# Attention scores through PSUM: two-bank units for the row maxima, one head at a time for the exponentials

## The chip, the cores and the metric

The kernel runs on one core of one Trainium2 chip. The metric is the device time of the whole program in microseconds. The changed kernel is compared with the kernel before on the same chip.

## The reference

A transformer block on x of 4 batches, 512 tokens and 128 features, all fp32:

```python
x = x + attn(layernorm(x))     # 16 heads of 8 features; q and k with rotary embedding; k, v from a 64-wide latent
#   scores = q k^T / sqrt(8); a key is allowed where its page (key // 32) <= the page of the query
#   attn = softmax(scores) v, then a 128x128 output projection
x = x + ffn(layernorm(x))      # gate: softmax over 8 experts, top 2 of (score + bias)
#   per chosen expert: (silu(x w1) * (x w3)) w2, 128 -> 352 -> 128, summed over the two experts
```

## The kernel before, in words

There is one instruction stream for each engine, written out by hand, and semaphores between them. q and k are split into three bf16 parts each and stacked in SBUF (`q_stack`, `k_stack`: 72 rows of parts, 16 rows that carry the page mask, 3 rows that carry the softmax shift), so that one bf16 matmul gives masked scores of fp32 quality.

**Maxima.** For batch b, `max_unit(b, n)` (TensorE, line 1001) makes scores with queries on the partitions and keys along the row, and `maximum(b, n)` (VectorE, line 693) reduces them over the keys. A unit fills one PSUM bank of `ps_a` (two banks, taken in turn): one head of 512 or 384 keys, two heads of 256, or four of 128. That is NMU = 44 units for a batch. A unit may be written once the unit two before it has been read (`max_read`). When all 44 are read, VectorE splits the 64 maxima of each partition into three bf16 parts (`split_maxima`), TensorE transposes them (line 1012), and SyncE sends them through DRAM into the shift rows of `q_stack` (`load_shift`).

**Exponentials.** After that, the scores are made again with keys on the partitions and the shift included (`scores`, line 1023), ScalarE takes the exponential (`exponentials`, line 545) into `prob`, and `values` (line 1035) multiplies with v and a column of ones. A batch has NG = 16 steps g: four groups of HG = 4 heads, and in each group the four key blocks kt = g % 4, with 512, 384, 256 and 128 queries. In a step the four heads go as two pairs; a pair has two banks of `ps_b` (four banks) and one ScalarE instruction of up to 1024 columns. A pair may be written once the exponential of two pairs before, that is the same pair of the step before, is done.

**Order of the work.** `pass_order` gives the order for TensorE and VectorE over the 16 steps of a pass. TensorE's step g is: a maximum unit, the side stages that have place g, a pair of scores, a maximum unit, a pair of scores, perhaps a third unit, and then the values of step g-1 (perhaps a fourth unit). `MAX_PER_STEP = (4, 3, 2, 2)` units go with the four key blocks. Units run AHEAD = 8 before the pass: a pass over attention batch b-1 finishes the maxima of batch b, and its last 8 units are the first of batch b+1.

The passes in order: first all 44 maxima of batch 0 and 8 of batch 1 with nothing beside them; then the loop body twice (attention of batches 0 and 1); then a pass with the routing of batch 0 woven in (`ROUTE_FIRST`, attention of batch 2, maxima of batch 3); then a pass without maxima, with the routing of batches 1 and 2 (`ROUTE_REST`, attention of batch 3); then the routing of batch 3, the expert blocks (40 of 128 rows) and the sums.

**Side work of a loop body.** It prepares batch b+1: x is transposed (step 0), four projections go to `ps_m` (steps 1 to 4), VectorE multiplies with the rotary tables (line 685), GpSimd and ScalarE split the result into bf16 parts (lines 418 to 431 and 517, 521; ScalarE's casts of q stand after the exponentials of steps 3 and 4, those of k after steps 5 and 6). SyncE's queue then holds, in this order: the heads of group 0 to DRAM (line 314, needs ScalarE's copy of line 538 after the exponentials of step 4), the q parts to DRAM (288), the q stack from DRAM (295), the heads of group 1 (the copy after step 8), the k parts (288), the k stack (298), the shift. TensorE waits for the stack (`stack_loaded`) just before the first unit of batch b+1, at the very end of step 12.

**Side work of the last two passes.** The routing stages of a batch (output projection, residual, second norm, transpose, gate logits, choice of experts, ranks, places) stand at fixed steps in TensorE's, VectorE's and ScalarE's streams; GpSimd sends the rows by 8 indirect DMAs for each batch (line 457) and computes the batch's standard deviation between them (line 452).

## Time and profile before

| | |
|---|---|
| time, median of 3 runs | 519.57 us (518.80 to 519.72) |
| span of the profiled execution | 518.7 us |
| PE, DVE, ACT, POOL busy | 313.9, 238.8, 157.3, 117.7 us |
| maxima, DVE (line 693) | 176 instructions, 108.4 us |
| exponentials, ACT (line 545) | 128 instructions, 85.0 us |

The profile gives no device time of its own for the profiled execution beside its span; the span lies 0.1 us below the fastest run shown. PE is TensorE, DVE VectorE, ACT ScalarE, POOL GpSimd, SP SyncE. PEclk is the granted TensorE clock: 1.00 is 2.4 GHz, 0.50 is 1.2 GHz. A mean duration of a group mixes both clocks unless its window lies in one.

### The profile page before, as it was taken

Reading aid. Unit: us, or ns where it says so; the run is one execution under the profiler, and the core shown is the slowest. Engines: PE = TensorE matmul, PEld = TensorE weight load, DVE = VectorE, ACT = ScalarE, POOL = GpSimd, SP = SyncE. Lnnn points to the kernel's source line nnn. Section 1 sums busy time; section 2 is a strip of 40 time slices with the busy share of each in tenths; the row PEclk is TensorE's granted clock in tenths of the full one; section 3 lists DMA queues with packets and bytes.
Section 4 is the critical chain, followed back from the end, with each engine's and each line's share of the span. In section 5 each row is a group of like instructions: output and inputs, shape, how many; then the busy total and the mean of one; then the engine's idle time right before and its main releaser. Section 6 shows DMA issues by size and latency. Waiting matters only on the chain.

```text
span 518.7 us, 7264 instructions
## 1 busy us (share of the span) xinstructions
PE 313.9 (61%) x1814; PEld 163.1 (31%) x1815; DVE 238.8 (46%) x674; ACT 157.3 (30%) x338; POOL 117.7 (23%) x123
## 2 busy tenths in 40 slices
PE   0741000078799609991488768875311999999960
PEld 0320000011234303440123323232211677777740
DVE  2330021079857506772288784725671233334324
ACT  0110001000048405571155446742001454454420
POOL 2050003500006100320000042151523143343340
PEclk9976555555579957996578869875555899999995
DMA  5110122523101341132320013922103111111108
GB/s 137 38 39 23 39 85 104 118 102 102 43 0 61 123 103 51 51 130 82 71 78 21 21 34 98 334 96 65 43 21 81 39 51 56 51 51 56 47 0 243
DMA packets 33960, 38.75 MB, mean 75 GB/s; under 512 B 4842, under 2 KB 28980, under 8 KB 33351
## 3 DMA queue, kind: packets, MB, share of 16 engines
q1 hardware_dynamic: 30032, 33.09, 22.3%
q0 software_dynamic: 2304, 4.22, 2.5%
q10 hardware_dynamic: 1602, 1.18, 1.0%
q8 instruction: 10, 0.16, 0.1%
q14 instruction: 12, 0.09, 0.1%
HBM read 25.68 MB, written 13.91 MB: 76 GB/s over the span
## 4 chain that ended last, share of the span: by engine, by line
PE 44%; DMA 20%; SPq 15%; DVE 12%; issue 4%; ACT 2%; POOL 1%; another core or an unknown queue 0%; POOLq 0%; ACTq 0%; DVEq 0%
DMA parts_dram<-parts 10%; PE ps_b L1161 10%; SPq L277 9%; PE ps_a L1001 8%; PE ps_o L1035 7%; PE ps_b L1023 6%; PE ps_m L1178 5%; DVE negmax L693 5%; DMA stack<-parts_dram 5%; SPq L283 3%; PE ps_a L1170 3%; DVE stack L769 2%; PE ps_m L978 1%; DMA stack<-heads_dram 1%; POOL rows_dram L457 1%
## 5 line engine op out<-in xcount | busy, mean ns | idle before, releaser
L1001 PE MATMUL ps_a<-stack 88*128 (+4 forms) x256 | 81.4, 376 | 116.6 <-DMA stack<-parts_dram 100.3
L693 DVE TENSOR_REDUCE negmax<-ps_a 128x1 f32<-128x512 f32 (+3 forms) x176 | 108.4, 640 | 91.0 <-PE ps_a L1001 87.4
L545 ACT ACTIVATE work<-ps_b 128x1024 f32<-128x1024 f32 (+3 forms) x128 | 85.0, 704 | 107.3 <-PE ps_b L1023 97.2
L1001 PEld LDWEIGHTS ps_a<-stack 88*128 88x128 bf16 (+1 forms) x256 | 23.8, 105 | 178.7 <-issue 128.1
L1023 PE MATMUL ps_b<-stack 91*128 (+4 forms) x256 | 63.8, 343 | 2.9 <-ACT work L545 1.7
L1161 PE MATMUL ps_b<-stack,work 128*128 x160 | 57.4, 483 | 1.9 <-issue 1.7
L1035 PE MATMUL ps_o<-work,v_aug 128*32 128x128 f32 (+3 forms) x512 | 56.5, 521 | 1.0 <-ACT work L545 1.0
L489 POOL DMA_INDIRECT y_dram<-work x40 | 39.1, 978 | 69.8 <-DVE work L911 34.6
L457 POOL DMA_INDIRECT rows_dram<-parts,place x32 | 31.4, 983 | 72.6 <-DVE parts L838 64.1
L418 POOL TENSOR_TENSOR split_area<-split_area 128x512 f32<-128x512 f32 x8 | 10.2, 1275 | 118.4 <-DVE split_area L685 118.1
L917 DVE TENSOR_TENSOR work<-ps_b,work 128x352 f32<-128x352 f32 x40 | 21.0, 525 | 32.5 <-ACT work L605 31.6
L1023 PEld LDWEIGHTS ps_b<-stack 91*128 (+1 forms) x256 | 25.4, 109 | 32.2 <-issue 15.0
L1178 PE MATMUL ps_m<-stack,work 128*128 (+1 forms) x240 | 33.6, 276 | 0.7 <-DVE work L922 0.6
L1161 PEld LDWEIGHTS ps_b<-stack,work 128*128 128x128 f32 x160 | 28.3, 197 | 13.2 <-issue 5.0
L605 ACT ACTIVATE work<-ps_b 128x352 f32<-128x352 f32 x40 | 18.6, 464 | 42.5 <-PE ps_b L1161 25.6
L1178 PEld LDWEIGHTS ps_m<-stack,work 128*128 128x128 f32 (+1 forms) x240 | 29.9, 191 | 1.3 <-issue 1.3
L643 DVE BATCH_NORM_STATS2 stats<-x_sb 128x6 f32<-128x128 f32 x16 | 3.5, 280 | 46.5 <-DMA x_sb<-L_attn_x 46.5
L517 ACT CAST parts<-split_area 128x512 bf16<-128x512 f32 x8 | 4.9, 616 | 65.2 <-POOL split_area L418 52.3
L911 DVE COPY work<-work 128x1 uint32<-128x1 uint32 x40 | 6.1, 153 | 38.5 <-DMA y_dram<-work 29.4
L1149 PE MATMUL ps_o<-eye,work 128*128 128x128 f32 x40 | 11.7, 292 | 17.5 <-DMA work<-rows_dram 17.5
L1170 PE MATMUL ps_a<-eye,work 128*128 128x128 f32 (+1 forms) x120 | 19.9, 274 | 0.1
L599 ACT COPY work<-ps_o 128x128 f32<-128x128 f32 x40 | 10.6, 266 | 30.5 <-PE ps_o L1149 27.3
(129 smaller groups left out, 313.5 us busy)
## 6 DMA issues: line engine op xcount, KB each, us to landing
stack<-parts_dram SPq DMA_DIRECT2D x24, 384.0 KB
heads_dram<-heads_sb SPq DMA_DIRECT2D x16, 256.0 KB
parts_dram<-parts SPq DMA_DIRECT2D x8, 384.0 KB, 12.2
stack<-L_ffn_w SPq DMA_DIRECT2D x2, 1408.0 KB
work<-rows_dram SPq DMA_DIRECT2D x40, 64.5 KB
stack<-heads_dram SPq DMA_DIRECT2D x8, 256.0 KB, 3.5
stack<-y_dram SPq DMA_DIRECT2D x8, 256.0 KB, 4.5
stack<-c_krows SPq DMA_DIRECT2D x4, 304.0 KB
```

Source lines behind the costliest of these rows:

```text
L277: sp.dma_start(q_stack[MASK_ROW:SHIFT_ROW, b, :].rearrange("p (h t) -> p h t", h=H), c_qrows.unsqueeze(1).to_broadcast([NPAGE, H, T])).the ...
L457: nc.gpsimd.indirect_dma_start(out=rows_dram, out_offset=bass.IndirectOffsetOnAxis(ap=place[:, k, j:j + 1], axis=0), in_=rows[:, k, j, :], ...
L489: nc.gpsimd.indirect_dma_start(out=y_dram, out_offset=bass.IndirectOffsetOnAxis(ap=where[:, k, :], axis=0), in_=y_rows[:, k, :], in_offset ...
L545: nc.scalar.activation(prob[:, g % 2, 2 * j:2 * j + 2, 0:n], ps_b2[:, j, :, 0:n], ACT.Exp, scale=SCALE).then_inc(exp_done, 1)
L693: nc.vector.tensor_reduce(m3[:, qt, h:h + nh], ps_a[:, n % 2, 0:nh * keys].rearrange("p (a k) -> p a k", a=nh), AXX, ALU.max, negate=True) ...
L917: nc.vector.tensor_tensor(hid[:, k % 2, :], ps_b[:, 2 * (k % 2) + 1, 0:HID], gate[:, k % 2, :], ALU.mult).then_inc(hid_done, 1)
L1001: last = nc.tensor.matmul(ps_a[:, n % 2, a * keys:(a + 1) * keys], qs(b, h0 + a, qt * P, P, SHIFT_ROW), ks(b, h0 + a, 0, keys, SHIFT_ROW), ...
L1023: last = nc.tensor.matmul(ps_b2[:, j, a, 0:T - kt * P], ks(b, h, kt * P, P, ROWS), qs(b, h, kt * P, T - kt * P, ROWS), start=True, stop=True)
L1035: last = nc.tensor.matmul(ps_o[a * AUG:(a + 1) * AUG, kt * P:T], v_aug[:, kt, HG * hg + a, :], prob[:, g % 2, a, 0:T - kt * P], start=kt = ...
L1161: last = nc.tensor.matmul(ps_b[:, 2 * (k % 2) + w, 0:HID], blkT[:, k % 2, :], w13[w][:, ds(e, 1), :], start=True, stop=True)
L1170: last = nc.tensor.transpose(ps_a[0:nj, k % 2, j * P:(j + 1) * P], hid[:, k % 2, j0:j0 + nj], eye[:])
L1178: last = nc.tensor.matmul(ps_m[:, 0:E], hidT[0:nj, k % 2, j * P:(j + 1) * P], w2_sb[0:nj, ds(e, 1), j, :], start=(j == 0), stop=(j == 2))
```

## The change

PSUM's six banks of the two tiles are divided the other way. `ps_a` gets four banks: a maximum unit is now two banks (two heads of 512 or 384 keys, four of 256, eight of 128), 22 units for a batch, one `tensor_reduce` of up to 1024 scores for each. `ps_b` gets two banks: scores and exponentials go head by head, and a head's scores may be written once the exponential of two heads before is done. So there are 256 ScalarE exponentials of up to 512 columns in place of 128 of up to 1024. The matmuls are the same ones in number and shape. AHEAD is 4 of the new units; the units per step are (2, 2, 1, 1, 2, 1, 1, 1), a second unit standing between the second and third head. With that, the first unit of batch b+1 and its wait for the stack move from the end of step 12 into its middle: two heads' scores of step 12 and the values of step 11 now come behind it.

At the start the projections of batches 0 and 1 use `ps_a`, so the wait for their readers (`rope_read`) now stands before the first maximum unit. In the expert blocks the two up-projections go to `ps_a` and the transposed product to `ps_b`; what is double buffered stays double buffered.

```diff
-MAX_UNITS = ([(3, h, 1) for h in range(H)] + [(2, h, 1) for h in range(H)]
-             + [(1, h, 2) for h in range(0, H, 2)] + [(0, h, 4) for h in range(0, H, 4)])
+MAX_UNITS = ([(3, h, 2) for h in range(0, H, 2)] + [(2, h, 2) for h in range(0, H, 2)]
+             + [(1, h, 4) for h in range(0, H, 4)] + [(0, h, 8) for h in range(0, H, 8)])
...
-NPAIR = 2 * NG
+NEXP = HG * NG
...
-        ps_a = ps("ps_a", [P, 2, T])
-        ps_b = ps("ps_b", [P, 4, T])
+        ps_a = ps("ps_a", [P, 2, 2, T])
+        ps_b = ps("ps_b", [P, 2, T])
...
-                for j in range(2):
-                    act.wait_ge(scores_ready, b * NPAIR + 2 * g + j + 1)
-                    nc.scalar.activation(prob[:, g % 2, 2 * j:2 * j + 2, 0:n], ps_b2[:, j, :, 0:n], ACT.Exp,
+                for j in range(HG):
+                    act.wait_ge(scores_ready, b * NEXP + HG * g + j + 1)
+                    nc.scalar.activation(prob[:, g % 2, j, 0:n], ps_b[:, j % 2, 0:n], ACT.Exp,
...
-                nc.vector.tensor_reduce(m3[:, qt, h:h + nh],
-                                        ps_a[:, n % 2, 0:nh * keys].rearrange("p (a k) -> p a k", a=nh),
+                nc.vector.tensor_reduce(m3[:, qt, h:h + nh].rearrange("p (w a) -> p w a", w=2),
+                                        ps_a[:, n % 2, :, 0:per * keys].rearrange("p w (a k) -> p w a k", a=per),
...
-                u = 2 * g + j
-                pe.wait_ge(exp_done, b * NPAIR + max(u - 1, 0) + GRANT)
-                for a in range(2):
-                    h = HG * hg + 2 * j + a
-                    last = nc.tensor.matmul(ps_b2[:, j, a, 0:T - kt * P], ks(b, h, kt * P, P, ROWS),
-                                            qs(b, h, kt * P, T - kt * P, ROWS), start=True, stop=True)
-                last.then_inc(scores_ready, 1)
+                u, h = HG * g + j, HG * hg + j
+                pe.wait_ge(exp_done, b * NEXP + max(u - 1, 0) + GRANT)
+                nc.tensor.matmul(ps_b[:, j % 2, 0:T - kt * P], ks(b, h, kt * P, P, ROWS),
+                                 qs(b, h, kt * P, T - kt * P, ROWS), start=True, stop=True).then_inc(scores_ready, 1)
...
+            pe.wait_ge(rope_read, 4 * 2)
             for n in range(NMU):
                 max_unit(0, n)
             transpose_shift(0)
-            pe.wait_ge(rope_read, 4 * 2)
...
-AHEAD = 8
-MAX_PER_STEP = (4, 3, 2, 2)
-assert NHG * sum(MAX_PER_STEP) == NMU
+AHEAD = 4
+MAX_PER_STEP = (2, 2, 1, 1, 2, 1, 1, 1)
+assert 2 * sum(MAX_PER_STEP) == NMU
...
-        left = MAX_PER_STEP[g % QT] if maxima else 0
+        left = MAX_PER_STEP[g % len(MAX_PER_STEP)] if maxima else 0
...
-        for j in range(2):
-            order.append(("scores", 2 * g + j))
-            if left > 1 + j:
+        for j in range(HG):
+            order.append(("scores", HG * g + j))
+            if j == 1 and left > 1:
                 maximum()
         if g:
             order.append(("values", g - 1))
-        if left > 3:
-            maximum()
```

## Rows read from the trace of the kernel before

**Rows 1.** The page: the span, and the chain that ended last, by engine.

```profile
span 518.7 us, 7264 instructions
PE 44%; DMA 20%; SPq 15%; DVE 12%; issue 4%; ACT 2%; POOL 1%; another core or an unknown queue 0%; POOLq 0%; ACTq 0%; DVEq 0%
```

**Rows 2.** Stages: stretch, its length, busy time of five engines, PEclk, DMA share, GB/s.

```profile
105.00:142.00 37.00, 30.19 (x76) 7.07 (x77) 33.26 (x57) 0.00 (x0) 0.00 (x0) 0.50 0.28 79
142.00:150.00 8.00, 7.53 (x21) 3.06 (x19) 4.30 (x7) 3.31 (x4) 0.00 (x0) 0.51 0.00 0
150.00:177.00 27.00, 26.34 (x205) 11.82 (x203) 20.12 (x34) 18.74 (x32) 11.31 (x11) 1.00 0.21 75
177.00:194.00 17.00, 0.00 (x0) 0.00 (x0) 0.93 (x5) 0.49 (x2) 0.00 (x0) 0.60 0.40 100
194.00:201.00 7.00, 6.80 (x24) 2.22 (x24) 3.70 (x7) 2.19 (x3) 0.00 (x0) 0.50 0.16 48
...
236.00:253.00 17.00, 0.00 (x0) 0.00 (x0) 0.84 (x4) 0.39 (x1) 0.00 (x0) 0.57 0.40 97
...
262.00:316.00 54.00, 42.57 (x296) 17.12 (x293) 41.29 (x114) 24.08 (x38) 9.63 (x10) 0.78 0.13 42
```

**Rows 3.** Groups by line and shape: count, busy us, mean ns, idle before.

```profile
L693 DVE TENSOR_REDUCE negmax<-ps_a 128x1 f32<-128x512 f32 x64 | 42.0, 688 | 73.1 <-PE ps_a L1001 72.0
L693 DVE TENSOR_REDUCE negmax<-ps_a 128x1 f32<-128x384 f32 x64 | 34.5, 555 | 9.3 <-PE ps_a L1001 8.4
L545 ACT ACTIVATE work<-ps_b 128x1024 f32<-128x1024 f32 x32 | 31.4, 1022 | 17.4 <-PE ps_b L1023 14.8 <-remote 2.6
L545 ACT ACTIVATE work<-ps_b 128x512 f32<-128x512 f32 x32 | 17.6, 595 | 23.3 <-PE ps_b L1023 18.0 <-issue 4.9
L545 ACT ACTIVATE work<-ps_b 128x256 f32<-128x256 f32 x32 | 11.1, 382 | 13.6 <-PE ps_b L1023 11.6 <-PE ps_o L1035 1.8
```

**Rows 4.** TensorE's score matmuls of the first loop body, 150 to 176 us.

```profile
L1023 PE MATMUL ps_b<-stack 91*128 x45 | 10.0, 298 | 0.0
```

**Rows 5.** Timeline of TensorE: start, us, instructions, idle before.

```profile
161.24 1.06 PE L1035 MATMUL ps_o<-work,v_aug 128*32 128x512 f32 x8
162.24 0.34 PE L1001 MATMUL ps_a<-stack 88*128 x1
287.51 0.60 PE L1023 MATMUL ps_b<-stack 91*128 91x512 bf16 x2
```

**Rows 6.** Timeline of ScalarE and TensorE where scores wait for an exponential.

```profile
332.50 1.94 ACT L545 ACTIVATE work<-ps_b 128x1024 f32<-128x1024 f32 x2 [2.24 <-PE ps_b L1023]
...
333.58 0.50 PE L1023 MATMUL ps_b<-stack 91*128 91x384 bf16 x2 [0.39 <-ACT work L545]
```

**Rows 7.** Timeline of SyncE's queue, batch 1's k stack and the first loop body.

```profile
124.05 1.15 SPq L298 DMA_DIRECT2D stack<-parts_dram  x3
...
164.69 2.88 SPq L295 DMA_DIRECT2D stack<-parts_dram  x3
168.53 0.37 SPq L314 DMA_DIRECT2D heads_dram<-heads_sb  x1
169.16 0.38 SPq L288 DMA_DIRECT2D parts_dram<-parts  x1
184.35 1.43 SPq L298 DMA_DIRECT2D stack<-parts_dram  x3
```

**Rows 8.** Timeline of TensorE, first loop body, from the wait for the stack on.

```profile
194.20 1.01 PE L1001 MATMUL ps_a<-stack 88*128 x2 [17.49 <-DMA stack<-parts_dram]
```

**Rows 9.** TensorE's maximum units of the pass with batch 0's routing, 262 to 316 us.

```profile
L1001 PE MATMUL ps_a<-stack 88*128 88x384 bf16 (+3 forms) x56 | 15.7, 346 | 9.3 <-DVE negmax L693 9.2
```

**Rows 10.** TensorE's score matmuls of the pass without maxima, 316 to 357 us.

```profile
L1023 PE MATMUL ps_b<-stack 91*128 91x512 bf16 (+3 forms) x64 | 14.6, 340 | 2.9 <-ACT work L545 1.7 <-issue 1.1
```

**Rows 11.** Timeline of TensorE in the same pass: its waits for routing.

```profile
331.45 0.20 PE L1109 MATMUL ps_m<-taken,count 128*128 128x8 bf16 x2 [1.04 <-DVE taken L815]
...
347.11 0.66 PE L1094 MATMUL ps_m<-eye,rope 128*128 128x128 f32 x4 [2.31 <-DVE rope L789]
```

More of the change, by code:

```diff
@@ L611, in copy_hidT @@
                 nj = HJ[2][1]
-                nc.scalar.copy(hidT[:, k % 2, 0:2 * P], ps_a[:, k % 2, 0:2 * P]).then_inc(hidT_copied, 1)
-                nc.scalar.copy(hidT[0:nj, k % 2, 2 * P:3 * P], ps_a[0:nj, k % 2, 2 * P:3 * P]).then_inc(hidT_copied, 1)
+                nc.scalar.copy(hidT[:, k % 2, 0:2 * P], ps_b[:, k % 2, 0:2 * P]).then_inc(hidT_copied, 1)
+                nc.scalar.copy(hidT[0:nj, k % 2, 2 * P:3 * P], ps_b[0:nj, k % 2, 2 * P:3 * P]).then_inc(hidT_copied, 1)
             def step(n, k, last=NBLK):
@@ L717, in _ @@
             for i in range(4):
-                rotate(0, i, ps_b[:, i])
+                rotate(0, i, ps_a4[:, i])
             norm_stats(1)
@@ L725, in _ @@
             for i in range(4):
-                rotate(1, i, ps_b[:, i])
+                rotate(1, i, ps_a4[:, i])
             for n in range(NMU):
@@ L999, in max_unit @@
                     pe.wait_ge(max_read, b * NMU + n - 1)
+                per = nh // 2
                 for a in range(nh):
-                    last = nc.tensor.matmul(ps_a[:, n % 2, a * keys:(a + 1) * keys], qs(b, h0 + a, qt * P, P, SHIFT_ROW),
+                    c = a % per * keys
+                    last = nc.tensor.matmul(ps_a[:, n % 2, a // per, c:c + keys], qs(b, h0 + a, qt * P, P, SHIFT_ROW),
                                             ks(b, h0 + a, 0, keys, SHIFT_ROW), start=True, stop=True)
@@ L1041, in _ @@
                 for i in range(4):
-                    project(b, i, ps_b[:, i])
+                    project(b, i, ps_a4[:, i])
                 project_v(b)
@@ L1067, in _ @@
                     elif what == "scores":
-                        scores(b - 1, n // 2, n % 2)
+                        scores(b - 1, n // HG, n % HG)
                     elif what == "values":
@@ L1121, in _ @@
                 elif what == "scores":
-                    scores(NB - 2, n // 2, n % 2)
+                    scores(NB - 2, n // HG, n % HG)
                 elif what == "values":
@@ L1130, in _ @@
                 if what == "scores":
-                    scores(NB - 1, n // 2, n % 2)
+                    scores(NB - 1, n // HG, n % HG)
                 elif what == "values":
@@ L1160, in up @@
                 for w in range(2):
-                    last = nc.tensor.matmul(ps_b[:, 2 * (k % 2) + w, 0:HID], blkT[:, k % 2, :], w13[w][:, ds(e, 1), :],
+                    last = nc.tensor.matmul(ps_a[:, k % 2, w, 0:HID], blkT[:, k % 2, :], w13[w][:, ds(e, 1), :],
                                             start=True, stop=True)
@@ L1169, in turn_hid @@
                 for j, (j0, nj) in enumerate(HJ):
-                    last = nc.tensor.transpose(ps_a[0:nj, k % 2, j * P:(j + 1) * P], hid[:, k % 2, j0:j0 + nj], eye[:])
+                    last = nc.tensor.transpose(ps_b[0:nj, k % 2, j * P:(j + 1) * P], hid[:, k % 2, j0:j0 + nj], eye[:])
                 last.then_inc(hidT_ps, 1)
```

10 lines of the change are left out of this document (5 added, 5 removed).

## The prediction

> **What bounds the kernel now.** I began with the page's chain, then the stages, and then went into each stage's timeline to see which wait ends last there. The chain is shared by many [rows 1]: TensorE has 44%, transfers and SyncE's queue 35%, VectorE only 12%. So a cheaper maximum is worth nothing by itself; it depends on the stage [rows 2]:
>
> - 105 to 142 us, 44 + 8 units with nothing beside them: VectorE is busy 33.3 of 37 us. It sets the pace.
> - 142 to 177 us, the first body up to its wait: TensorE is busy 26.3 of 27 us once its clock is at 2.4 GHz. It sets the pace, VectorE (20.1) and ScalarE (18.7) have room.
> - 177 to 194 us: all engines stand. TensorE waits 17.5 us for the k stack of the next batch [rows 8]. The second body has the same hole at 236 to 253 us.
> - 262 to 316 us: VectorE is busy 41.3 of 54 us, maxima and routing in one stream; TensorE stands 9.2 us because a unit was not yet read [rows 9].
> - 316 to 357 us: no maxima. TensorE and ScalarE go hand in hand, with waits for routing [rows 11].
>
> What the hole means decides the bodies. The q stack is issued at 164.69, the k parts at 169.16, the k stack at 184.35, and TensorE goes on at 194.20 [rows 7, 8]. The k parts stand in the same queue behind the q stack, so I take their landing from the q stack's issue: the k stack follows that by 19.7 us. Whatever delays the q stack delays the end of the hole; what happens later in steps 5 to 12 falls into the hole and costs nothing.
>
> **The maxima.** A reduction of 512 takes 688 ns, one of 384 takes 555 [rows 3]: 1.04 ns an element and 156 ns for the instruction. The trace has none over two banks; I take 1.22 us for 1024 and 0.955 for 768. The bounds: no saving (1.38) and all of the 156 ns. At the start 22 units replace 44 and save 22 x 0.156 = 3.4 us; the first now needs two matmuls before VectorE starts (+0.43 at 1.2 GHz). But batch 1's units cannot start before its stack: issued at 124.05, and by the body's row 9.85 us later (184.35 to 194.20), that is at 133.9 [rows 7, 8]. The split of batch 0 would end at 131.8, so the wait eats part: unit 0 of batch 1 starts 1.7 us earlier, and four units in place of eight save 4 x 0.156 = 0.6 more. Startup: **-2.2 us**. The wait for `rope_read` moved ahead of the units ends long before the stack lands (no cost: VectorE, which does the rotations, stands idle for 72 us in all before units of 512, nearly all of it before a stack [rows 3]; uncovered, it would cost what the rotations are late).
>
> **The exponentials.** An instruction of 1024 takes 1022 ns, 512: 595, 256: 382 [rows 3], so 0.83 ns a column and some 170 to 180 ns each; for 384 I take 488 and for 128, which no row shows, 275. Two in a row overlap by 0.10 (two of 1022 end after 1.94) [rows 6]. ScalarE has room for that. What counts is the loop of two one-bank buffers. Today no score matmul of 150 to 176 us waits at all [rows 4], since a pair's buffer was freed a whole step before. In the new order head 2 of a step waits for head 0's exponential of the same step, and head 3 for head 1's; the exponential starts only when the matmul has drained. TensorE has nothing else to do there, because the values of step g-1 stand behind head 3.
>
> With s for the streaming of one head's scores, L for the drain and T for one exponential: from head 0's start, head 3 can start after s + L + (T - 0.10) + T + about 0.10 (the hand-off; row 6 has under 0.1). Without waits it would start after 3s. So TensorE loses **L + 2T - 2s** a step. Two matmuls of 512 take 0.60 and one of 384 takes 0.34 at 2.4 GHz [rows 5]: s = 0.21 for 512, L = 0.18. The loss is 0.95, 0.84, 0.73, 0.62 us for the four key blocks, 3.1 for a group of heads. A second unit (steps 0, 1 and 4 of eight) fills 0.3 to 0.4 of it. At 1.2 GHz s doubles and the loss is some 0.5 a step. Bounds: zero, if something I don't see fills the gap, and the sum as it stands.
>
> *Bodies, up to the q stack.* It hangs on ScalarE's copy of group 0 and its cast after step 4. Steps 0 to 3 lose 0.53 + 0.42 + 0.73 + 0.62 = 2.3 us and step 4 a little on ScalarE: **+2.4 for each body, +4.8**. Between steps 4 and 8 the k parts fall back by 2 us more; I price that at nothing, because they land behind the q stack anyway (if they did not, +2 a body).
>
> *Bodies, behind the hole.* Two heads' scores of step 12 and the values of step 11 are now behind the wait, on a TensorE at 1.2 GHz [rows 2]: 2 x 0.43 us of scores, and values of 128 queries, a quarter of those of 512 that take 1.00 us at the full clock [rows 5], so 0.5: 1.4 us. Steps 13 to 15 lose 0.5 + 0.5 + 0.6 = 1.6. **+3.0 for each body, +6.0**, from +1.4 to +4 (all of it at the low clock).
>
> *Pass with batch 0's routing.* The 16 steps would lose 10 us at 2.4 GHz, about 8 with the stretches at half the clock. Against that, two units are now four banks deep: TensorE can go on into the next step while VectorE does the choice of experts or the places, and most of the 9.2 us of waits go [rows 9]; the row of maxima is 18 x 0.156 = 2.8 us shorter, though only part lies on the path. Written out step by step, the maxima end 2 us earlier and the last values 1.5 us earlier: **-1.5**, from -4 to +3.
>
> *Pass without maxima.* No second unit fills the gap. Up to the ranks at step 8 (331.45 today, after 1.04 us of wait [rows 11]) the eight steps lose 6.3; of that the waits that are there today hide 2.8: this 1.04 and most of the 1.7 us for exponentials [rows 10]. Ranks come 3.5 later. From there GpSimd's eight sends and the second norm hang, which end the wait at 347.11 [rows 11]; they move along. TensorE's own way there loses five steps more, some 0.6 each, 3.1, and the 2.31 us wait absorbs most: it reaches that point 0.9 after the norm, 4.4 later than today. Steps 13 to 15 add 2.1. **+6.5**, from +3 to +9.
>
> *The expert blocks.* Same buffers in depth, same instructions: **0**.
>
> **The clock.** Cold stretches end today after stretches in which TensorE had no gap: it was busy 6.8 of 7 us from 194 and 7.5 of 8 us from 142 before the clock rose; in 105 to 142, busy 30.2 of 37 us, it never rose [rows 2]. The loop of two buffers puts gaps into just these stretches. I take **+2 us** for a later rise in some of them, between 0 and +12: with the clock low a step's matmuls cost about 1.5 us more. The Trainium skill ("TensorE: Matmul & The Clock Gate", section "A second HAM failure mode: psum-queue depth-cycling") warns of this form: cycling through PSUM banks makes the engine idle between groups so often that its clock goes up and down. By it the upper end would be the case; by the two full stretches above, the lower half.
>
> **Sum:** -2.2 + 4.8 + 6.0 - 1.5 + 6.5 + 0 + 2 = +15.6 us. The profiled span is 518.7 [rows 1] and its sum 534.3; the median of the runs lies 0.9 above that span, so I say **535 us**.
>
> **The rivals.**
>
> 1. *The clock stays low* for most of the attention passes. For: 105 to 142 above, and the pass at 262 to 316, which has a mean of 0.78 with TensorE busy 42.6 of 54 us. Against: the bodies' projections are long matmuls without gaps. Eight more steps at the low clock than the +2 has, at 1.5 us: +12, near 547.
> 2. *The hole's end does not move* (the transfer hides the loss): were the k stack's landing set by the queue alone and not by step 4, the +4.8 is gone: near 530. Against: the q parts wait for GpSimd and ScalarE, not for the queue.
> 3. *Faster.* TensorE's loss in the loop of two buffers is nearly nothing, because exponentials keep up with single heads and the maximum matmuls fill in. Place: heads 2 and 3 of each step. Then startup -2.2, routing pass -4 (waits gone, no loss), and only the moved work behind the hole, +2.8: near 516. It decides if the loss is under 0.1 us a step in place of 0.6 to 0.95. Against: 2T alone is 0.55 to 1.19, and 2s only 0.1 to 0.4.
> 4. *The change hardly counts*: the loss of the bodies falls into the hole and the last pass waits for routing anyway: +1 to +6, near 523.
>
> **Chances.** Forecast (529 to 542) 0.52; rival 1 0.16; rival 2 0.10 (still slower); rival 3 0.07; rival 4 0.15. The range reaches from 523 to 550, from the middle of rival 4 to past rival 1. A change of 0.2% (1.0 us) is about what this measurement can tell from none: faster 0.07, within 0.2% 0.03 (the edge between rivals 3 and 4), slower 0.90.
>
> **What would show it.** Right: 88 reductions, those of 1024 at about 1.22 us; TensorE's score matmuls idle for ScalarE by 0.3 to 0.6 us, two times a step; TensorE busy in the bodies some 75 to 80% in place of 97; the first hole ending within 0.5 us of today's time and the second some 5 us later; the routing pass no longer than today; the last pass 6 us longer. Wrong: if score matmuls start without waits, or the reduction over two banks costs more than 1.38, or the clock row shows the bodies at 0.5. Most likely to be off are the routing pass and the clock, as both turn on waits that move.

## The result: 4.4% slower

| | before | after |
|---|---|---|
| median of the runs, us | 519.51 (518.80 to 519.72, 4 runs) | 546.64 (540.93 to 556.74, 4 runs) |
| profiled execution: its own time and span, us | span 518.7 | 540.93, span 539.1 |
| ratio, 95% interval | | 1.0435 [1.0401, 1.0469] |

The four times of the changed kernel are 540.93, 551.40, 541.89 and 556.74; here and in every ratio below, executions more than 1.5% above the fastest of their kernel are left out, so this ratio rests on the two lower ones and is smaller than the medians alone would give. By it the changed kernel takes 542 us. The forecast is compared below, stage by stage, with the profiled execution of 540.93 us.

The page of the kernel after: the span, the busy time of the engines, the granted clock in 40 slices, and the chain that ended last.

```profile
span 539.1 us, 7348 instructions
PE 328.6 (61%) x1814; PEld 163.7 (30%) x1815; DVE 228.6 (42%) x586; ACT 171.3 (32%) x466; POOL 117.4 (22%) x123
...
PEclk9967555555699656988559985859655799999995
...
PE 44%; DMA 22%; SPq 15%; DVE 6%; issue 4%; ACT 4%; POOL 3%; ACTq 0%; POOLq 0%; DVEq 0%
```

VectorE's share of the chain has halved against [rows 1] (12% to 6%) and ScalarE's has doubled (2% to 4%). The maxima did become cheaper, and the kernel is slower all the same.

Where the 20.5 us went is read by stages. The bounds are events of the trace: the first score matmul of each pass (S0), the first matmul after the wait for the k stack, and the last values matmul. Microseconds, with the mean granted clock in brackets:

| stage | before | after | difference | forecast |
|---|---|---|---|---|
| start to the first S0 | 142.67 | 141.27 | -1.40 | -2.2 |
| body 1, S0 to the stack | 51.53 (0.80) | 52.65 (0.82) | +1.12 | +2.4 |
| body 1, behind the hole | 10.45 (0.67) | 16.40 (0.50) | +5.95 | +3.0 |
| body 2, S0 to the stack | 48.99 (0.85) | 51.99 (0.86) | +3.00 | +2.4 |
| body 2, behind the hole | 8.90 (0.70) | 15.55 (0.50) | +6.65 | +3.0 |
| pass with batch 0's routing | 53.45 (0.78) | 53.39 (0.82) | -0.06 | -1.5 |
| pass without maxima | 40.72 (0.81) | 46.34 (0.76) | +5.62 | +6.5 |
| the rest | 161.88 | 161.47 | -0.41 | 0 |
| the clock, wherever | | | in the rows above | +2 |
| sum | 518.60 | 539.05 | +20.5 | +15.6 |

Stages of the kernel after (the columns of [rows 2]): the startup, the first body, its hole, what is behind the hole, the same behind the second hole, the routing pass and the pass without maxima.

```profile
105.00:129.00 24.00, 20.52 (x64) 5.52 (x64) 22.25 (x21) 0.00 (x0) 0.00 (x0) 0.50 0.30 94
...
141.00:178.00 37.00, 33.01 (x209) 13.27 (x207) 20.67 (x21) 22.68 (x56) 11.27 (x11) 0.94 0.16 59
178.00:194.00 16.00, 0.73 (x4) 0.30 (x3) 2.07 (x5) 1.08 (x2) 0.00 (x0) 0.55 0.41 95
194.00:210.00 16.00, 14.88 (x69) 4.66 (x69) 5.39 (x6) 6.29 (x16) 0.61 (x1) 0.50 0.08 25
...
262.30:277.80 15.50, 14.37 (x66) 4.11 (x67) 5.10 (x5) 6.29 (x16) 0.56 (x1) 0.50 0.08 23
277.80:331.20 53.40, 42.65 (x283) 15.91 (x281) 39.00 (x95) 26.47 (x69) 9.02 (x10) 0.82 0.13 42
331.20:378.00 46.80, 39.51 (x250) 14.78 (x246) 20.22 (x97) 27.93 (x73) 10.51 (x11) 0.76 0.45 138
```

The rows to look at are those from 194.00 and from 262.30: TensorE busy 14.9 of 16 us and 14.4 of 15.5, and its clock 0.50 for the whole of both. Its busy share is high because the same matmuls take longer at 1.2 GHz. Before, the clock was back at 2.4 GHz 6.8 us after the first hole (201.0 against 194.20) and 5.4 us after the second; now it comes back after 16.4 us (210.3 against 193.91) and after 23.1.

Groups by line and shape in the kernel after, VectorE's reductions and ScalarE's exponentials; they answer to [rows 3].

```profile
L693 DVE TENSOR_REDUCE negmax<-ps_a 128x2 f32<-128x1024 f32 x32 | 38.5, 1224 | 80.3 <-PE ps_a L1003 80.2
L693 DVE TENSOR_REDUCE negmax<-ps_a 128x2 f32<-128x768 f32 x32 | 30.3, 958 | 27.2 <-PE ps_a L1003 26.9
...
L545 ACT ACTIVATE work<-ps_b 128x512 f32<-128x512 f32 x64 | 34.7, 596 | 47.5 <-PE ps_b L1023 47.1
L545 ACT ACTIVATE work<-ps_b 128x384 f32<-128x384 f32 x64 | 28.1, 490 | 15.3 <-PE ps_b L1023 15.1
...
L545 ACT ACTIVATE work<-ps_b 128x128 f32<-128x128 f32 x64 | 15.1, 276 | 22.2 <-PE ps_b L1023 22.2
```

Every price that [rows 3] lacked came out within 4 ns: 1.224 and 0.958 us for the reductions over two banks (1.22 and 0.955 taken), 490 and 276 ns for the exponentials (488 and 275 taken).

TensorE's timeline in the first body of the kernel after, steps 5 and 6 (start, us, instructions, idle before).

```profile
159.61 0.49 PE L1023 MATMUL ps_b<-stack 91*128 x2
160.63 0.72 PE L1023 MATMUL ps_b<-stack 91*128 x2 [0.53 <-ACT work L545]
161.28 1.07 PE L1034 MATMUL ps_o<-work,v_aug 128*32 128x512 f32 x8
162.28 0.50 PE L1003 MATMUL ps_a<-stack 88*128 x2
162.62 0.38 PE L1023 MATMUL ps_b<-stack 91*128 x2
163.48 0.56 PE L1023 MATMUL ps_b<-stack 91*128 x2 [0.48 <-ACT work L545]
```

Heads 0 and 1 go in one piece; head 2 then waits 0.53 us, and the pair of heads 2 and 3 takes 0.72 in place of 0.49, since head 3 waits inside its record. So the step loses 0.53 + 0.23 = 0.76 us where the formula gave 0.84, and the next one (256 queries) 0.48 + 0.18 = 0.66 where it gave 0.73. In [rows 4] no score matmul waited.

The same view behind the first hole, at 1.2 GHz; its first line answers to [rows 8].

```profile
193.91 1.01 PE L1003 MATMUL ps_a<-stack 88*128 x2 [15.24 <-DMA stack<-parts_dram]
194.72 1.06 PE L1023 MATMUL ps_b<-stack 91*128 x2
195.71 0.66 PE L1034 MATMUL ps_o<-work,v_aug 128*32 128x128 f32 x8
...
198.56 0.88 PE L1023 MATMUL ps_b<-stack 91*128 x2 [0.38 <-ACT work L545]
199.37 1.94 PE L1034 MATMUL ps_o<-work,v_aug 128*32 128x512 f32 x8
...
203.07 0.67 PE L1023 MATMUL ps_b<-stack 91*128 x2 [0.37 <-ACT work L545]
...
206.73 0.53 PE L1023 MATMUL ps_b<-stack 91*128 x2 [0.37 <-ACT work L545]
```

The lines at 194.72 and 195.71 are the work that now stands behind the wait. Between 194 and 210 us TensorE idles only three times, 1.1 us in all. The eight values matmuls of 512 take 1.94 us here and 1.06 at 2.4 GHz [rows 5].

SyncE's queue in the first body of the kernel after, beside [rows 7].

```profile
163.87 2.89 SPq L295 DMA_DIRECT2D stack<-parts_dram  x3
170.44 0.37 SPq L314 DMA_DIRECT2D heads_dram<-heads_sb  x1
171.07 0.39 SPq L288 DMA_DIRECT2D parts_dram<-parts  x1
183.73 1.43 SPq L298 DMA_DIRECT2D stack<-parts_dram  x3
```

The last k parts went out 7.2 us behind the q stack (before: 4.5), yet the k stack followed it by 19.86 us (19.66). The k parts' landing was set by the q stack in front of them, as the forecast took it.

### The profile page after: what moved, and what is told of

Same layout as the page of the kernel before. It is cut to its first block, busy times and chain, and to the rows that moved or that the text cites. A ratio compares the mean times of both kernels' runs of the same rounds, so it can differ in the third digit from the quotient of the medians.

```text
span 539.1 us, 7348 instructions
## 1 busy us (share of the span) xinstructions
PE 328.6 (61%) x1814; PEld 163.7 (30%) x1815; DVE 228.6 (42%) x586; ACT 171.3 (32%) x466; POOL 117.4 (22%) x123
## 3 DMA queue, kind: packets, MB, share of 16 engines
q10 hardware_dynamic: 1602, 1.18, 1.1%
## 4 chain that ended last, share of the span: by engine, by line
PE 44%; DMA 22%; SPq 15%; DVE 6%; issue 4%; ACT 4%; POOL 3%; ACTq 0%; POOLq 0%; DVEq 0%
DMA parts_dram<-parts 14%; PE ps_a L1158 10%; SPq L277 9%; PE ps_o L1034 8%; PE ps_b L1023 8%; PE ps_a L1003 6%; DMA stack<-parts_dram 5%; PE ps_m L1175 5%; ACT work L545 4%; SPq L283 3%; POOL rows_dram L457 3%; PE ps_b L1167 2%; PE ps_m L978 1%; DVE negmax L693 1%; DMA stack<-y_dram 1%
## 5 line engine op out<-in xcount | busy, mean ns | idle before, releaser
L693 DVE TENSOR_REDUCE negmax<-ps_a 128x2 f32<-128x1024 f32 (+3 forms) x88 | 97.4, 1127 | 119.1 <-PE ps_a L1003 118.5
L545 ACT ACTIVATE work<-ps_b 128x512 f32<-128x512 f32 (+3 forms) x256 | 99.0, 436 | 114.3 <-PE ps_b L1023 113.1
L1003 PE MATMUL ps_a<-stack 88*128 (+4 forms) x256 | 68.2, 386 | 103.2 <-DMA stack<-parts_dram 96.3
L1023 PE MATMUL ps_b<-stack 91*128 (+4 forms) x256 | 76.9, 355 | 23.1 <-ACT work L545 21.3
L1003 PEld LDWEIGHTS ps_a<-stack 88*128 88x128 bf16 (+1 forms) x256 | 20.3, 108 | 156.2 <-issue 122.7
L1034 PE MATMUL ps_o<-work,v_aug 128*32 128x128 f32 (+3 forms) x512 | 59.1, 547 | 0.0
L1158 PE MATMUL ps_a<-stack,work 128*128 x160 | 56.7, 478 | 1.8 <-issue 1.7
L917 DVE TENSOR_TENSOR work<-ps_a,work 128x352 f32<-128x352 f32 x40 | 21.0, 525 | 33.1 <-ACT work L605 31.1
L1158 PEld LDWEIGHTS ps_a<-stack,work 128*128 128x128 f32 x160 | 28.2, 196 | 13.1 <-issue 5.0
L605 ACT ACTIVATE work<-ps_a 128x352 f32<-128x352 f32 x40 | 18.5, 463 | 42.1 <-PE ps_a L1158 39.3
L1146 PE MATMUL ps_o<-eye,work 128*128 128x128 f32 x40 | 11.7, 292 | 17.7 <-DMA work<-rows_dram 17.7
## 6 DMA issues: line engine op xcount, KB each, us to landing
parts_dram<-parts SPq DMA_DIRECT2D x8, 384.0 KB, 10.5
```

The lines of the kernel that those rows point to most:

```text
L545: nc.scalar.activation(prob[:, g % 2, j, 0:n], ps_b[:, j % 2, 0:n], ACT.Exp, scale=SCALE).then_inc(exp_done, 1)
L605: nc.scalar.activation(gate[:, k % 2, :], ps_a[:, k % 2, 0, 0:HID], ACT.Silu).then_inc(gate_done, 1)
L693: nc.vector.tensor_reduce(m3[:, qt, h:h + nh].rearrange("p (w a) -> p w a", w=2), ps_a[:, n % 2, :, 0:per * keys].rearrange("p w (a k) -> ...
L917: nc.vector.tensor_tensor(hid[:, k % 2, :], ps_a[:, k % 2, 1, 0:HID], gate[:, k % 2, :], ALU.mult).then_inc(hid_done, 1)
L1003: last = nc.tensor.matmul(ps_a[:, n % 2, a // per, c:c + keys], qs(b, h0 + a, qt * P, P, SHIFT_ROW), ks(b, h0 + a, 0, keys, SHIFT_ROW), st ...
L1023: nc.tensor.matmul(ps_b[:, j % 2, 0:T - kt * P], ks(b, h, kt * P, P, ROWS), qs(b, h, kt * P, T - kt * P, ROWS), start=True, stop=True).the ...
```

## The experiments

Each is timed against the kernel before on the same chip; ratios stand with their 95% interval. "Tails" are the two stretches behind the holes, 16.40 and 15.55 us in the kernel after, 10.45 and 8.90 before. Stages are read from one profiled execution of each kernel, whose own time is given where it lies well off the median.

**1. The exponentials alone, two buffers and four.** The kernel before, its maxima untouched, with the scores and exponentials head by head. The two kernels differ in one number: `DEPTH` is 2 in the first and 4 in the second.

```diff
+DEPTH = 2
...
-                    nc.scalar.activation(prob[:, g % 2, 2 * j:2 * j + 2, 0:n], ps_b2[:, j, :, 0:n], ACT.Exp,
+                    nc.scalar.activation(prob[:, g % 2, j, 0:n], ps_b[:, j % DEPTH, 0:n], ACT.Exp,
...
+                    pe.wait_ge(exp_done, b * NEXP + max(u + 1 - DEPTH, 0) + GRANT)
+                    nc.tensor.matmul(ps_b[:, i % DEPTH, 0:T - kt * P], ks(b, h, kt * P, P, ROWS),
```

> The kernel before with one edit: exponentials and their scores head by head in two one-bank buffers; maxima, AHEAD and the place of the wait for the stack stay as before. Theory (the loop of two buffers carries the slowdown): TensorE loses 0.6 to 0.95 us a step, the bodies' q stack 2 us later each, the part behind the hole 2 to 5 us longer each, the routing pass some 8 us longer as it lacks the four-bank depth, the last pass 5 to 6 us longer: 540 to 550 us. Rival (the two-bank units or the moved wait carry it): at most 523 us.

> As the run with two buffers, but heads take turns in all four one-bank buffers, so that a head's scores wait for the exponential of the same head one step before. 256 exponentials as there. Theory (depth, not the number of exponentials, costs): score matmuls hardly wait in the bodies, only the last pass, where ScalarE has little room, grows by 1 to 3 us: 519 to 524 us. Rival (the 128 extra ScalarE instructions cost): 530 us or more.

Two buffers: 550.33 us (four runs from 536.36 to 554.11, too scattered for a ratio; the lowest is 3.3% above the kernel before, 519.04). Four buffers: 518.76, ratio 0.9999 [0.9967, 1.0032]. TensorE's score matmuls over the whole run, first with two buffers (an execution of 553.62 us), then with four (516.18 us):

```profile
L1024 PE MATMUL ps_b<-stack 91*128 (+4 forms) x256 | 82.2, 382 | 17.3 <-ACT work L546 15.5
```

```profile
L1024 PE MATMUL ps_b<-stack 91*128 (+4 forms) x256 | 63.5, 332 | 1.2 <-ACT work L546 0.8
```

So 128 more exponential instructions cost nothing that can be measured, and two more banks take away the whole loss: ScalarE's time is not the price, the depth is. That the loop of two buffers costs hardly anything (rivals 3 and 4) is out. How much two buffers alone cost, the four scattered runs don't say more exactly than that the lowest is 3.3% up. The tails of the profiled execution are 11.43 and 12.31 us: 1.0 and 3.4 longer than before, where 2 to 5 each were expected.

**2. Something to do between head 1 and head 2.** The kernel after with the values of step g-1 moved from behind head 3 to between heads 1 and 2.

```diff
             order.append(("scores", HG * g + j))
+            if j == 1 and g:
+                order.append(("values", g - 1))
             if j == 1 and left > 1:
                 maximum()
-        if g:
-            order.append(("values", g - 1))
```

> The changed kernel with one edit of order: the values of step g-1 stand between the second and the third head of step g in place of behind the fourth. Their 0.35 to 1.0 us then fill TensorE's wait for the exponential of head 0. Theory (TensorE has nothing to do in the loop): most of the 0.6 to 0.95 us a step comes back, and with it the clock after the holes in part: 518 to 528 us. Rival (ScalarE's chain of exponentials is the limit, whatever TensorE does): 536 us or more.

523.23 us, 1.0034 [0.9991, 1.0076]: nine tenths of the loss are gone with two lines moved. The score matmuls of the kernel after and of this one, over the whole run:

```profile
L1023 PE MATMUL ps_b<-stack 91*128 (+4 forms) x256 | 76.9, 355 | 23.1 <-ACT work L545 21.3
```

```profile
L1023 PE MATMUL ps_b<-stack 91*128 (+4 forms) x256 | 74.0, 351 | 8.3 <-ACT work L545 5.6
```

Waits fall by 15.7 us, yet not all of that was on the path. By stages, this kernel's profiled execution (525.39 us, above its median) against that of the kernel after: tails 11.54 and 11.59 (-4.86, -3.96), bodies up to the stack -1.66 and -1.61, startup -1.18, routing pass -1.41, pass without maxima -1.04. The startup's code is the same in both, so its -1.18 is scatter. In the tails, 0.66 us each is work that is no longer there: the values of step 11 now stand right behind head 1 of step 12, ahead of the wait for the stack. TensorE's idle time falls by only 0.6 us in both together, since the filled tails have waits too, later on. The rest is in the clock (stages of this kernel, its first body and its tails):

```profile
141.00:174.50 33.50, 32.52 (x215) 13.62 (x213) 20.43 (x21) 21.92 (x56) 11.28 (x11) 0.95 0.18 63
191.08:202.62 11.54, 10.46 (x62) 3.74 (x63) 5.33 (x6) 6.31 (x16) 0.61 (x1) 0.81 0.12 35
253.00:264.60 11.60, 11.03 (x58) 3.45 (x59) 5.10 (x5) 5.92 (x16) 0.22 (x1) 0.69 0.10 31
```

It rose 4.3 us after the first hole (195.4 against 191.08) and 7.3 us after the second, not 16.4 and 23.1 us after them.

**3. The wait where it was.** The kernel after with batch b+1's first unit, and so the wait for the stack, back at the end of step 12.

```diff
-            if j == 1 and left > 1:
+            if j == 1 and left > 1 and unit != NMU:
                 maximum()
         if g:
             order.append(("values", g - 1))
+        if left > 1 and g == 12:
+            maximum()
```

> The changed kernel with the first unit of the next batch, and its wait for the stack, put back to the end of step 12, behind all four heads and the values of step 11. Theory: that work (two heads' scores and one product of values, 1.8 us in the changed kernel's trace at the low clock, 193.91+0.8 to 196.3) falls into the hole again: each part behind a hole 1.4 to 2 us shorter than the 16.4 and 15.5 us now, the sum 3 to 4 us: 537 to 538 us. Rival (the moved wait carries most of the 12.6 us by which the two parts grew): 532 us or less.

540.21 us, 1.0418 [1.0380, 1.0455]. The tails are 14.85 and 14.00, 1.55 us shorter each, which is the moved work (1.4 by the forecast). The whole kernel doesn't show the 3.1 us: 537 to 538 us were expected. In the profiled execution the first body up to the stack and the routing pass were 1.5 and 1.8 us longer than in the kernel after, and the end came at the same time. In both the clock differs: in the body it rose 7.0 us after S0 (4.2 in the kernel after), and the routing pass had a mean of 0.69 (0.82). The first tail's stage row:

```profile
194.40:209.20 14.80, 13.67 (x60) 4.64 (x61) 5.58 (x6) 4.62 (x13) 0.61 (x1) 0.50 0.09 27
```

The clock is still at 1.2 GHz throughout: the place of the wait is worth its 1.55 us and doesn't bring the clock back.

**4. Both.** The edits of 2 and 3 together.

> The changed kernel with both edits: values between the second and third head, and the wait for the stack behind step 12. Theory (the two costs add): 3 us less than with the values moved alone, 518 to 521 us, the parts behind the holes 9.5 to 10.5 us. Rival (with the loop filled, the moved wait costs nothing more): as with the values moved alone, 523 us.

522.08 us, 1.0047 [1.0013, 1.0082]. Tails 10.77 and 10.53. Now the 2 x 2 is complete, for the sum of both tails:

| | values behind head 3 | values between |
|---|---|---|
| wait after head 1 of step 12 | 31.95 (after) | 23.13 |
| wait behind step 12 | 28.85 | 21.30 |

Before it was 19.35. The order is worth 7.6 to 8.8 us, the place of the wait 1.8 to 3.1. The two ranges are one difference of 1.3 us: the two values products of step 11, 0.66 us each, leave the tail with either edit alone. The lower left and the lower right cell have the same matmuls in the tails, and of the 7.6 us between them TensorE's idle time makes only 0.5; the other 7.1 are the same matmuls taking longer. The parts behind the holes are 0.3 us at most above the 9.5 to 10.5 that were expected, but for the whole kernel the second adds nothing to the first that can be measured: 1.0047 and 1.0034 lie in one another's interval, as the rival had it.

**5. The clock alone.** The kernel after with TensorE kept at work in the hole: 60 matmuls whose result nobody reads, into a PSUM bank that is free there, ahead of the wait for the stack. This is work added, and nothing of the rest is changed.

```diff
                         if n == 0:
+                            pe.wait_ge(v_copied, b + 2)
+                            for _ in range(60):
+                                nc.tensor.matmul(ps_m[:], qs(b, 0, 0, P, SHIFT_ROW), ks(b, 0, 0, T, SHIFT_ROW),
+                                                 start=True, stop=True)
                             pe.wait_ge(stack_loaded, b * STACK_DMAS + STACK_DMAS)
```

> The changed kernel with 60 extra score-like matmuls of 512 columns into the free tile ps_m ahead of the wait for the stack, in both loop bodies; their result is not used. At the full clock they take 13 us of a hole of 15 to 16 us. Theory (the part behind the hole was underpriced because the clock stays at 0.50 there): clock 1.00 behind the holes, each part 3 to 5 us shorter (16.4 and 15.5 us now), 529 to 535 us. Rival (the moved scores and values and the loop's waits set it, not the clock): parts shorter by under 1 us, 538 us or more.

540.60 us, 1.0376 [1.0335, 1.0418]: the expectation was missed. TensorE's timeline around the first hole:

```profile
179.45 13.12 PE L1064 MATMUL ps_m<-stack 88*128 x60
194.82 0.64 PE L1003 MATMUL ps_a<-stack 88*128 x2 [2.26 <-DMA stack<-parts_dram]
195.32 0.63 PE L1023 MATMUL ps_b<-stack 91*128 x2
195.88 0.59 PE L1034 MATMUL ps_o<-work,v_aug 128*32 128x128 f32 x8
196.40 1.03 PE L1003 MATMUL ps_a<-stack 88*128 x2
```

The first matmuls behind the hole run at 2.4 GHz (two matmuls of a unit in 0.64 us, not in 1.01). From 196.0 the clock is at 1.2 GHz again, 1.2 us behind the hole with its 2.26 us of waiting, and it stays so until 202.8; behind the second hole it was down from 260.9 to 274.5. The tails gained 3.2 and 1.3 us (13.21 and 14.22), and the pass without maxima was 4.9 longer, with a mean clock of 0.63 in place of 0.76. That a full clock at the hole's end keeps itself up here was wrong. That the tails are shorter where the clock is higher is right.

**6. All three.** The filling on top of 4 (order, wait and 60 filling matmuls).

> The changed kernel with values between the heads, the wait behind step 12 and the 60 filling matmuls. Theory (loop filled and clock kept): the parts behind the holes 8 to 9 us, 515 to 518 us, faster than before by 0.3 to 0.8%. Rival (the last pass, with twice the ScalarE instructions and no maxima to hide them, keeps its 4 to 5 us): 519 to 521 us.

521.37 us, 1.0017 [0.9977, 1.0057], just above the rival's 519 to 521. The two tails:

```profile
192.80:202.00 9.20, 8.12 (x61) 3.20 (x61) 5.33 (x6) 4.75 (x13) 0.61 (x1) 1.00 0.13 42
251.70:261.00 9.30, 8.78 (x56) 2.83 (x57) 5.00 (x5) 4.29 (x13) 0.14 (x1) 0.82 0.12 39
```

In the first tail the clock stays at 2.4 GHz, although here too TensorE waited 2.17 us at the hole's end. In the second, after 2.28 us of waiting, it falls 1.5 us behind the hole as in experiment 5, but is back after 3.4 us, where it took 6.8 and 13.6 us there. So the short wait can still cost the clock, and with the values between it returned sooner. (The place of the wait differs from experiment 5 too; these two runs don't separate it from the order.) The tails are 9.12 and 9.39, the level of the kernel before. The interval doesn't separate it from experiment 4.

**7. The filling in the kernel before.** Its tails start cold too [rows 2], so the filling was put into it alone, 60 matmuls.

> The kernel before with the same 60 filling matmuls ahead of its wait for the stack. It has no loop of two buffers, so the clock, once high, should stay high behind the hole. Theory (the clock is worth its share there): the parts behind the holes, 10.5 and 8.9 us, shrink to 7.5 to 8.5: 515 to 517.5 us. Rival (clock worth nothing since ScalarE and VectorE set the pace there): parts unchanged, 519 us.

518.62 us, 1.0017 [0.9993, 1.0041]: no gain, and the tails are 10.45 and 8.68 us, as good as unchanged (in the profiled execution, which at 513.03 us is the fastest of its twelve). The trace shows why it can't settle what the clock is worth (TensorE's first matmul behind the hole):

```profile
192.36 1.01 PE L1001 MATMUL ps_a<-stack 88*128 x2 [4.97 <-DMA stack<-parts_dram]
```

The filling ended 4.97 us before the stack was there, and the clock had fallen in between (0.5 from 188.9 to 199.1). The hole was not filled. It is taken up in 10.

**8. Pairs in the pass without maxima.** That pass has no maxima, so the four banks of `ps_a` stand free there. The kernel after, with scores and exponentials of this pass alone in pairs, as before the change.

```diff
+                if isinstance(b, int) and b == NB - 1:
+                    for j in range(2):
+                        act.wait_ge(scores_ready, b * NEXP + 2 * g + j + 1)
+                        nc.scalar.activation(prob[:, g % 2, 2 * j:2 * j + 2, 0:n], ps_a[:, j, :, 0:n], ACT.Exp,
+                                             scale=SCALE).then_inc(exp_done, 1)
...
+                        for a in range(2):
+                            h = HG * hg + j + a
+                            last = nc.tensor.matmul(ps_a[:, j // 2, a, 0:T - kt * P], ks(b, h, kt * P, P, ROWS),
```

> The changed kernel, but in the last attention pass, which has no maxima, the exponentials go in pairs again, in the four banks of ps_a that are free there. The other passes keep the loop of two buffers. Theory (the last pass grew by 5.6 us because of the loop): it falls from 46.3 back to 40 to 42 us, the rest stays: 535 to 537 us. Rival (it grew because routing comes late or the clock is low whatever the loop does): pass at 45 us or more, 540 us.

538.37 us, 1.0347 [1.0294, 1.0400]. The pass takes 42.00 us in place of 46.34 (before: 40.72), at nearly the same mean clock (0.78 and 0.76), so 4.3 of its +5.6 are the loop's. In the profiled execution the routing pass was 5.9 us longer than in the kernel after, at a mean clock of 0.59, which is why its own total doesn't show the gain in full.

Up to the pass without maxima this kernel is the kernel after, and so it shows how far the clock scatters where the code is the same. Its first tail:

```profile
195.12:209.04 13.92, 12.31 (x70) 4.03 (x71) 5.35 (x6) 6.29 (x16) 0.61 (x1) 0.70 0.09 29
```

The clock rose 8.2 us after the first hole, not 16.4, and this tail is 2.5 us shorter than the 16.40; after the second hole it took 31.5 us, and that tail is 15.55 as in the kernel after.

**9. The best of these, and with the filling.** Values between, wait behind step 12, pairs in the last pass; then the same with 72 filling matmuls.

```diff
+            if j == (1 if maxima else 3) and g:
+                order.append(("values", g - 1))
```

> Two-bank maxima with everything that the runs so far point to: values between the second and third head in the passes with maxima, the wait for the stack behind step 12, and pairs of exponentials in ps_a in the last pass with the order of before. Theory (loop filled, start 2 us earlier, last pass as before): 514 to 517 us, faster than before by 0.4 to 1%. Rival (the gains of the two-bank units lie off the path and the single heads keep a cost): 518 to 520 us, no difference.

> As the kernel with values between, wait behind and pairs in the last pass, with 72 filling matmuls ahead of the wait for the stack in both bodies (15.4 us at the full clock, holes of 15 to 16). Theory (clock kept high behind both holes saves 1.5 us each): 2 to 3 us less than without the fill. Rival (the clock falls again soon and another stretch pays for it, or the fill ends after the stack has landed): no difference or 1 us more.

Without filling 516.99 us, 0.9973 [0.9943, 1.0002]: not to be told from the kernel before. With it 515.21 us, 0.9904 [0.9864, 0.9944]: faster than the kernel before in that ratio, but three of its eight executions, 528.47 to 535.42 us, are not in it. Stages of the one with filling (an execution of 511.17 us, near its fastest): the end of the first body with the hole in it, the stretch behind it, the same behind the second, and the routing pass:

```profile
170.00:194.00 24.00, 23.36 (x133) 10.66 (x132) 5.69 (x9) 5.45 (x15) 0.00 (x0) 1.00 0.35 92
194.00:210.00 16.00, 14.45 (x93) 5.18 (x92) 11.15 (x12) 9.81 (x24) 0.61 (x1) 1.00 0.24 73
...
262.00:270.00 8.00, 7.63 (x53) 2.98 (x53) 7.90 (x12) 5.00 (x14) 0.00 (x0) 1.00 0.25 69
270.00:317.00 47.00, 37.96 (x299) 16.05 (x298) 34.15 (x102) 28.32 (x66) 10.88 (x11) 0.93 0.17 51
```

The tails are 9.47 and 8.67 us and the routing pass 47.12 (before: 53.45), with a mean clock of 0.93 in place of 0.78. The 72 matmuls leave no wait at the end of either hole.

**10. Is that gain the new division, or the clock?** The kernel before with nothing but 80 filling matmuls, enough to reach the stack.

> The kernel before with 80 filling matmuls ahead of its wait for the stack, 17 us at the full clock, so that they reach the end of its holes of 17.5 us; with 60 the clock had fallen again before the stack landed. Theory (the best kernel so far, 0.9904 of before, owes its gain mostly to the kept clock): parts behind the holes 8 to 8.5 us each, time 0.99 to 0.995 of before. Rival (the two-bank units and the filled loop give the gain, the clock little): 0.998 or more.

514.80 us, 0.9926 [0.9885, 0.9967] (one of its executions took 1681 us and is no part of this ratio). TensorE around the first hole:

```profile
177.78 17.44 PE L1067 MATMUL ps_m<-stack 88*128 x80
196.14 0.59 PE L1001 MATMUL ps_a<-stack 88*128 x2 [0.93 <-DMA stack<-parts_dram]
```

Here the clock stayed up: tails 8.02 and 7.27 against 10.45 and 8.90. They are also 1.4 us shorter each than the tails of 9 at the same clock, so behind the holes the order of 9 still costs something; in what, these runs don't separate. The intervals of this kernel and of the one in 9 overlap, so nothing shows that the new division is worth anything once the clock is kept; most of what 9 gained is had by filling the hole in the kernel before.

## Why the prediction came out as it did

The forecast of 535 has the right side, and the loop of two buffers that it rests on is what the experiments show. Its narrow range, 529 to 542, holds the profiled execution of 540.93 us but not the median of 546.64; the wide one, 523 to 550, holds both. Its sum is 4.9 us short (+15.6 against +20.5, both from span to span), and one term accounts for nearly all of that (4.6). The step from the span to the median is small too: 0.9 us were added, while the profiled execution of the kernel after takes 1.8 more than its span.

*The startup, -2.2; measured -1.4.* The chain of reductions shrank as worked out. Batch 1's stack let its first unit start at 134.60 us, not at 133.9; that is 0.7 of the 0.8 missing. The term itself scatters: with the same code up to there, S0 lies between 139.60 and 141.46 us in the nine traces with two-bank units, in the mean 1.8 us ahead of the five with one-bank units.

*Bodies up to the q stack, +2.4 each.* From S0 to the q stack's issue the second body lost 2.41 us (19.06 to 21.47), just as forecast. The first lost 0.58 (22.02 to 22.60), because its clock rose 4.2 us after S0 and not 7.1 us after it. Then each hole ended 0.5 to 0.6 us later behind the q stack than before, a term that the sum had at nothing. The first hole ended at 193.91, 0.3 us from [rows 8] as foreseen; the second at 262.30, 8.65 later where 5 were foreseen, since the first tail is in that. Rival 2 (the hole's end does not move) fails on the second body.

*Behind the holes, +3.0 each, and the clock, +2; measured +5.95 and +6.65.* **This is the step that was mis-sized: the clock.** The moved work was 1.4 a tail and measures 1.55 (experiment 3). The loop was put at 1.6 a tail, and TensorE's idle time grew by 1.9 us in both together. Of the 12.6 us that leaves 7.6, which are the same matmuls at 1.2 GHz where they would have run partly at 2.4; the clock was put at 2 for the whole kernel. Experiment 2 gives the same from the other side: 8.8 us shorter, of which 1.3 are the values of step 11 and 0.6 idle time, so 6.9 are the clock.

The prediction saw that the loop puts gaps into just the stretches in which the clock recovers, and then took 2 from a range of 0 to 12. The rows it leaned on, the two stretches without a gap, are no evidence for the lower half of that range: that the clock comes back in stretches without gaps says nothing good of one with them. How far the order decides it, the traces without filling show together (us from the end of the hole to the rise to 2.4 GHz, first and second hole):

| score matmuls wait for ScalarE soon behind the hole | | they don't | |
|---|---|---|---|
| after | 16.4, 23.1 | before | 6.8, 5.4 |
| wait behind step 12 (3) | 17.7, 15.7 | four buffers (1) | 4.2, 7.3 |
| pairs in the last pass (8) | 8.2, 31.5 | values between (2) | 4.3, 7.3 |
| | | values between, wait behind (4) | 3.7, 5.0 |
| | | the same with pairs (9) | 6.1, 6.3 |

On the right it is 3.7 to 7.3 us in ten cases, on the left 8.2 to 31.5 in six, with five of them above 15. So gaps that are small against the stretch (1.1 of 16 us) go with a late return, but not to the same degree each time. And the kernel of experiment 1 with two buffers, in its execution of 553.62 us, took 6.1 and 21.2 us, although TensorE's view shows no idle time in its second tail. What else delays the return stays open. In the kernels with the values between, TensorE waits as well, but at about 10 us behind the hole, when the clock is up.

The Trainium skill ("TensorE: Matmul & The Clock Gate", section "A second HAM failure mode: psum-queue depth-cycling") has the clock going up and down where the engine idles between groups of matmuls. The trace doesn't show that as a cost of this loop: in the routing pass and the last one the clock changes level seven times in the kernel after, but eleven times in the kernel before. Behind the holes it stayed down instead.

*The loop of two buffers.* L + 2T - 2s gave 0.84 and 0.73 us for steps that measure 0.76 and 0.66. TensorE is busy 33.0 of 37 us in the first body, 89%, where 75 to 80% were foreseen (a second unit or a projection stands in part of the gaps). The body's loss was right all the same, because it was summed step by step and not from that share.

*The routing pass, -1.5; measured -0.06.* Both halves are in this view of the kernel after, TensorE's groups from 277.8 to 331.2 us, beside [rows 9]:

```profile
L1023 PE MATMUL ps_b<-stack 91*128 91x512 bf16 (+3 forms) x64 | 18.6, 353 | 5.4 <-ACT work L545 5.0
L1003 PE MATMUL ps_a<-stack 88*128 88x384 bf16 (+3 forms) x55 | 11.9, 331 | 2.8 <-DVE negmax L693 2.8
```

The waits for VectorE fell from 9.2 to 2.8 us, as worked out; 5.0 us of waits for ScalarE came in. That the pass came out no longer than before is in part luck with the clock: the same code takes 53.39 us at a mean clock of 0.82 here, 53.70 at 0.79 in experiment 5, 55.17 at 0.69 in 3 and 59.30 at 0.59 in 8.

*The pass without maxima, +6.5; measured +5.6.* The same view from 331.2 to 378 us, beside [rows 10, 11]:

```profile
L1023 PE MATMUL ps_b<-stack 91*128 91x512 bf16 (+3 forms) x64 | 20.0, 372 | 7.0 <-ACT work L545 6.7
```

Waits for exponentials went from 1.7 to 6.7 us, and the waits for routing, 1.0 and 2.3 in [rows 11], are no longer there: 5.0 more and 3.3 less, and the rest is the clock (0.76 against 0.81). That routing's waits would swallow part of the loss was right; experiment 8 gives the whole back but 1.3 us.

*Rival 1, the clock low for most of the passes.* In the profiled execution it doesn't hold: the bodies up to the stack have 0.82 and 0.86. But the tails stayed at 0.50 throughout, and the 7.6 us that this cost there lie between the 2 that the forecast has for the clock and the 14 of this rival.

*The expert blocks, 0; measured -0.4.* Right.

What stays open: why the clock of the profiled executions differs so much from kernel to kernel in the two passes behind the bodies (0.59 to 0.93 in the routing pass), and so why experiments 3 and 8 gave back in one stage what they gained in another. No single run here separates it.

## What to carry to other kernels

Before splitting a PSUM area into fewer and smaller buffers, write down one turn of the loop: fill, drain, read, reuse, and count what the filling engine has to do in between; here some 1 us of values per turn, standing behind head 3 and not behind head 1, was the difference between 1.0435 and 1.0034. Price the gaps twice where TensorE comes out of a long wait, once as gaps and once as the clock that comes back late. And where a wait for a transfer recurs, work for TensorE that ends just before the transfer does may be worth more than the change under study (0.9926 for the kernel before, with 80 useless matmuls); if it ends too early it is worth nothing.

## What the runs showed of the hardware that was not expected

- Behind a long wait, gaps of about 0.4 us, 1.1 us in 16, went with a TensorE that stayed at 1.2 GHz for 16.4 us; with the values between, it was at 2.4 GHz after 4.3 us. Over six holes with such gaps behind them it took 8.2 to 31.5 us, over ten without 3.7 to 7.3.
- A full clock at the end of a hole is not kept by itself. With 2.0 to 2.3 us of waiting in front, it fell 1.2 to 1.7 us into the work behind three of four holes (experiments 5 and 6). It then came back after 6.8 and 13.6 us with the gaps, after 3.4 us without. With 0.9 and 0.6 us of waiting it was kept at both holes (experiment 10).
- A reduction over two PSUM banks costs what its columns cost: 1.224 us for 1024 whether it yields 2 or 8 maxima, 0.958 for 768, without a price for crossing the banks.
- 128 more exponential instructions in a kernel of 519 us cost nothing (0.9999 [0.9967, 1.0032]), as long as their buffers are deep enough.
